# A graph layer on one core: x loaded 14 pairs ahead, first blocks of adj later, masks of two half steps formed while h is made

## The diff under test

SyncE loads the first 14 pairs of x, then one more after each store of a self term, and the blocks of half steps 0, 1 and (two of them) 2 after given pairs. ScalarE forms its masks of half step 0 two pairs earlier, and those of half step 3 behind the first copy of the sums. VectorE forms its masks of half steps 0 and 1 inside the pair loop, the transposes a pair later than the masks, with the low halves (`low_of_t`) ahead of them, and merges the first sums ahead of the last operands of half step 2. The waits that this order needs are added in `form` and `turn_other`.

```diff
--- before.py
+++ after.py
@@ -64,10 +64,17 @@
 A22, A11, A12, A21 = range(4)
 
 
-FORM_STEPS_S = {22: A12, 24: A21}
-FORM_STEPS_V = {26: A22, 28: A11}
+FORM_STEPS_S = {20: A12, 22: A21}
+FORM_STEPS_V = {23: A22, 25: A11}
+TURN_STEPS_V = {24: A22, 26: A11}
 TURN_STEPS = {30: (A12, A21)}
 DIFFERENCE_STEP = 31
+
+NEXT_STEPS_V = {27: A22, 28: A11}
+
+X_AHEAD = 14
+LOAD_STEPS = {12: A12, 14: A21, 16: A22, 18: A11}
+NEXT_LOADS = {21: (1, A12), 23: (1, A21), 24: (1, A22), 26: (1, A11), 28: (2, A22), 29: (2, A11)}
 
 ACT_NORMS_FIRST, DVE_NORMS_FIRST = (0, 1), ()
 ACT_NORMS, DVE_NORMS = (0,), (1,)
@@ -270,26 +277,26 @@
             load_x(3)
             sp.dma_start(b_cols, b_cols_in[:, :]).then_inc(b_loaded, DONE)
             sp.dma_start(bc_row, b_comb.rearrange("(a n) -> a n", a=1).partition_broadcast(P)).then_inc(b_loaded, DONE)
-            for j in range(4, LATE):
+            for j in range(4, X_AHEAD):
                 load_x(j)
-            for j in range(PAIRS - 2, PAIRS):
-                load_x(j)
-            load_step(0)
 
             sp.wait_ge(c_ready, 1)
             sp.wait_ge(w_product, 2)
-            for j in range(LATE, PAIRS - 2):
-                load_x(j)
             for j in range(PAIRS):
                 store_own(j)
-                for b in [b for steps in (FORM_STEPS_S, FORM_STEPS_V) for at, b in steps.items() if at + 1 == j]:
-                    load_block(1, b)
+                if j + X_AHEAD < PAIRS:
+                    load_x(j + X_AHEAD)
+                if j in LOAD_STEPS:
+                    load_block(0, LOAD_STEPS[j])
+                if j in NEXT_LOADS:
+                    load_block(*NEXT_LOADS[j])
 
             sp.wait_ge(projected, PAIRS)
             for n in range(RING):
                 sp.wait_ge(own_stored[n], len(range(n, PAIRS, RING)) * DONE)
-            load_step(2)
             load_again(0)
+            load_block(2, A12)
+            load_block(2, A21)
             load_step(3)
             load_again(1)
             for r in range(PAIRS):
@@ -444,10 +451,12 @@
                 act.wait_ge(product_done, 7 * (2 * r + 2))
                 act.activation(prod_b[:, 2, :], banks[:, M1, P:D], ACT.Copy).then_inc(low_copied, 1)
 
-            for i in range(1, 4):
-                form_both(i)
+            form_both(1)
+            form_both(2)
             for r in range(PAIRS):
                 copy_low_a(r)
+                if r == 0:
+                    form_both(3)
                 copy_low_b(r)
                 for i in (2 * r + 4, 2 * r + 5):
                     if i < STEPS:
@@ -589,6 +598,8 @@
 
             def form(i, b):
                 dve.wait_ge(stage_full[b], (i + 1) * DONE)
+                if i >= 1:
+                    dve.wait_ge(turned_v, 2 * (i - 1) + 1 + (b == A11))
                 dve.tensor_scalar(mask[:, b, :], stage[:, b, :], 0.0, float(MINUS_ONE_BYTE),
                                   ALU.is_gt, ALU.mult).then_inc(formed_v, 1)
 
@@ -602,6 +613,8 @@
 
             def turn_other(i, b):
                 dve.wait_ge(formed_s, 2 * i + 1 + (b == A21))
+                if i >= 1:
+                    dve.wait_ge(operand_ready, 3 * (i - 1) + 2)
                 dve.transpose(turned[:, b - A12, :], mask[:, b, :].bitcast(U32)).then_inc(turned_s, 1)
 
             def differences(i):
@@ -716,29 +729,35 @@
                 for p in STATS_AHEAD.get(j, (j + 9,)):
                     if p < PAIRS:
                         stats_of(p)
+                if j >= 3:
+                    low_of_t(j - 3)
                 if j in FORM_STEPS_V:
                     form(0, FORM_STEPS_V[j])
-                    turn_own(0, FORM_STEPS_V[j])
+                if j in TURN_STEPS_V:
+                    turn_own(0, TURN_STEPS_V[j])
+                if j in NEXT_STEPS_V:
+                    form(1, NEXT_STEPS_V[j])
                 if j in TURN_STEPS:
                     dve.wait_ge(h_turned, PAIRS)
                     for b in TURN_STEPS[j]:
                         turn_other(0, b)
                 if j == DIFFERENCE_STEP:
                     differences(0)
-                if j >= 3:
-                    low_of_t(j - 3)
 
             for n in range(RING):
                 dve.wait_ge(own_stored[n], len(range(n, PAIRS, RING)) * DONE)
             dve.wait_ge(combined, PAIRS)
-            for i in range(1, 3):
-                make_first(i)
-                make_second(i)
-                make_third(i)
+            dve.wait_ge(t_low, 2 * PAIRS)
+            make_second(1)
+            make_third(1)
+            make_first(2)
+            make_second(2)
             for r in range(PAIRS):
                 i = 2 * r + 3
                 merge_a(r)
                 outer_sums(r)
+                if r == 0:
+                    make_third(2)
                 if i < STEPS:
                     form(i, A22)
                 add_bias(r)
```

## What the kernel has to compute

```python
h = jnp.maximum(_layernorm(x, axis=-1), 0.0)        # x: 8192 x 256 float32
mask = (adj > 0).astype(h.dtype)                    # adj: 8192 x 8192 int32, 0 or 1
deg = jnp.sum(mask, axis=1, keepdims=True)
agg = mask @ h / jnp.maximum(deg, 1.0)
combined = jnp.concatenate([h @ W_self + b_self, agg @ W_nb + b_nb], axis=-1)
out = x + relu(combined @ W_comb + b_comb)
```

## Where the time went without the edit

| | us |
|---|---|
| median of 3 runs | 941.41 (941.06 to 942.09) |
| the profiled execution, its own time | 939.12 |
| its span in the trace | 937.3 |
| TensorE matmul busy | 898.5 (96%) |
| VectorE busy | 769.4 (82%) |
| ScalarE busy | 389.8 (42%) |
| GpSimd busy | 98.3 (10%) |

### Profiler output for the unedited kernel

The page is one execution under the profiler, slowest core; times in us unless marked ns, Lnnn a source line. Parts: engine busy times, 40 slices in busy tenths (PEclk is TensorE's granted clock), DMA queues, the critical chain, the costliest instruction groups (busy, mean ns, idle before and its releaser), DMA issues.

```text
span 937.3 us, 18648 instructions
## 1 busy us (share of the span) xinstructions
PE 898.5 (96%) x7704; PEld 756.5 (81%) x7704; DVE 769.4 (82%) x1316; ACT 389.8 (42%) x391; POOL 98.3 (10%) x164
## 2 busy tenths in 40 slices
PE   7599997899999999999999999999999999999997
PEld 4254456788888888888888888888888888888886
DVE  6499897888888888888888888888888888888883
ACT  5488964333333333333333333333333333333320
POOL 4498870000000000000000000000000000000000
PEclk9899999899999999999999999999999999999999
DMA  9822358999999999999999999999999999999950
GB/s 327 317 80 79 113 208 320 394 392 385 384 371 374 376 371 380 387 386 366 380 371 377 364 377 379 365 367 386 377 356 379 371 376 379 371 376 374 388 215 12
DMA packets 65460, 312.78 MB, mean 334 GB/s; under 512 B 6880, under 2 KB 16224, under 8 KB 32608
## 3 DMA queue, kind: packets, MB, share of 16 engines
q1 hardware_dynamic: 65376, 311.59, 84.2%
HBM read 294.78 MB, written 16.78 MB: 332 GB/s over the span
## 4 chain that ended last, share of the span: by engine, by line
PE 82%; DVE 9%; DMA 4%; ACT 3%; issue 2%; POOL 1%; SPq 0%; POOLq 0%; ACTq 0%; DVEq 0%
PE banks L538 82%; DMA stage<-in_adj_dram 2%; DMA out_dram<-operands 2%; DVE t L581 2%; DVE xh L568 2%; DVE few L554 2%; DVE t L562 1%; ACT mask L400 1%; DVE t L578 1%; PE banks L493 1%; DVE few L557 0%; DMA t<-in_L_gnn_W_comb_dram 0%; ACT operands L384 0%; ACT t L394 0%; DVE mask L592 0%
## 5 line engine op out<-in xcount | busy, mean ns | idle before, releaser
L538 PE MATMUL banks<-t,operands 128*128 128x257 f16 x7168 | 788.9, 273 | 9.5 <-DVE work L642 8.8
L538 PEld LDWEIGHTS banks<-t,operands 128*128 128x128 fp8e4 x7168 | 699.2, 98 | 99.3 <-issue 9.0
L400 ACT ACTIVATE mask<-stage,few 128x2048 fp8e4<-128x2048 int32 x128 | 252.6, 1999 | 301.4 <-DVE turned L605 253.8
L592 DVE TENSOR_SCALAR mask<-stage 128x2048 uint8<-128x2048 int32 x128 | 154.1, 1225 | 5.8 <-DMA stage<-in_adj_dram 5.8
L642 DVE TENSOR_TENSOR work<-banks,work 128x512 f32<-128x512 f32 x32 | 22.1, 692 | 113.1 <-ACT work L439 113.1
L484 PE MATMUL banks<-t,xh 128*128 128x512 f16 x384 | 90.0, 384 | 0.7 <-DVE xh L568 0.7
L619 DVE TENSOR_TENSOR operands<-turned,operands 128x1024 uint32<-128x1024 uint32 x64 | 78.4, 1225 | 8.8 <-DVE turned L605 0.5
L601 DVE STREAM_TRANSPOSE operands<-mask 128x512 uint32<-128x512 uint32 x128 | 83.1, 687 | 0.1
L605 DVE STREAM_TRANSPOSE turned<-mask 128x512 uint32<-128x512 uint32 x128 | 81.9, 678 | 0.0
L621 DVE TENSOR_TENSOR operands<-turned,operands 128x1024 uint32<-128x1024 uint32 x64 | 78.5, 1226 | 0.0
L484 PEld LDWEIGHTS banks<-t,xh 128*128 128x128 f16 x384 | 37.6, 98 | 41.6 <-issue 2.2
(11 more groups left out here) (50 smaller groups left out, 363.9 us busy)
## 6 DMA issues: line engine op xcount, KB each, us to landing
stage<-in_adj_dram SPq DMA_DIRECT2D x256, 1024.0 KB, 7.9
out_dram<-operands SPq DMA_DIRECT2D x32, 256.0 KB, 2.4
xh<-in_x_dram SPq DMA_DIRECT2D x32, 256.0 KB, 9.2
own<-out_dram SPq DMA_DIRECT2D x32, 256.0 KB, 10.1
out_dram<-xh SPq DMA_DIRECT2D x32, 256.0 KB, 4.0
t<-in_x_dram SPq DMA_DIRECT2D x30, 256.0 KB, 7.6
t<-in_L_gnn_W_comb_dram SPq DMA_DIRECT2D x2, 256.0 KB, 4.8
turned<-in_x_dram SPq DMA_DIRECT2D x2, 256.0 KB, 9.9
```

The costliest lines, as they stand in the source:

```text
L400: act.activation(mask[:, b, :].bitcast(FP8), stage[:, b, :], ACT.Sigmoid, bias=steep, scale=STEEP, saturate=False).then_inc(formed_s, 1)
L538: mm = pe.matmul(banks[:, n, 0:width], bytes_of[:, c, :, s], t16[:, KQ * h + SUB * c + s, n, 0:width], start=(h == 0 and c == 0 and s == 0 ...
L592: dve.tensor_scalar(mask[:, b, :], stage[:, b, :], 0.0, float(MINUS_ONE_BYTE), ALU.is_gt, ALU.mult).then_inc(formed_v, 1)
```

## Forecast, written ahead of the run

Before the long product stage VectorE was taken to set the pace, with TensorE waiting; 11.9 + 8.8 + 0.8 + 1.0 - 2.4 = 20.1 us off 941.4 gave 921.3 us, 8 times in 10 between 916.5 and 928.0.

## On the chip

Change in run time: -2.4%.

The kernel after takes 919.35 us (918.97 to 919.61, 4 runs); the kernel before, timed beside it, 941.47 us (4 runs). The ratio is 0.9764, with a 95% interval of 0.9747 to 0.9781: 22.1 us less. The profiled executions took 939.12 and 918.97 us, with spans of 937.3 and 917.2 us, so a trace of each can account for 20.1 us of it.

What follows compares the result with a forecast made beforehand.

Steps and rivals of the forecast that it cites:

- the sum: Whole kernel: 11.9 + 8.8 + 0.8 + 1.0 - 2.4 = 20.1 us less than 941.4 us.
- The standstill of 11.9 us in the pair loop: Pair loop: the fourth eviction waits 12.72 us for a store behind loads; VectorE's 11.92 us idle would go, 11.9 us less.
- Two masks more in the loop: Pair loop: two added VectorE masks, 1.21 us each (1.75 us in a crowded spot), would lengthen the path by 2.4 us.
- The 8.8 and 0.8 us in TensorE: After the loop: TensorE's waits for the first merge (8.8 us) and half step 1's first transposed mask (0.8 us) would go.
- The low clock: Behind TensorE's wait: 2.00 us busy at clock 0.50 would run at full clock, 1.0 us less.
- The other side: Pair loop: ten blocks among stores each stop the eviction ring some 2.7 us, 27 us in all, giving 948 us; slower: 0.04.

## Review

### Why the prediction was right, and which of its steps were not

921.3 us were predicted, between 916.5 and 928.0; 919.35 were measured. The gain has two causes: the first stores no longer stand behind loads (with the new load order of x and half step 0 alone the kernel took 928.90 us beside 942.29 of the kernel before), and TensorE no longer stands before half steps 1 and 2 (with the new masks, order of sums and loads of half steps 1 and 2, but the old loads of x and half step 0, it took 931.80 us). In the traces of before and after, the first product starts 10.66 us earlier, TensorE's waits before half steps shrink by 7.81 us, and the rest of the span by 1.63 us: 20.1 us in all. The two gains measured alone, 13.4 and 10.5 us, add up to 23.9 beside 22.1 for the whole; by the traced spans to 17.0 beside 20.1.

- **That the sum came out at 20.1 us is luck.** Forecast and traces agree to 0.1 us, but no term does. The start of the first product was to come 9.5 us earlier (11.9 less 2.4 for two masks), and it came 10.66 earlier; the waits were to shrink by 9.6 us and shrank by 7.81; the low clock was to give 1.0 us and the rest of the span gave 1.63. The errors of +1.2, -1.8 and +0.6 us cancel.

- **The standstill of 11.9 us in the pair loop would go: right.** With the new load order alone the first product came at 122.25 us instead of 133.53, so 11.28 us. The prediction named x and adj together; the split is 2.90 us for x and 9.98 us for the first 4 MB of adj, by the kernel that kept adj late and loaded x all at once (first product at 125.77 us; 122.87 with neither ahead, 135.75 with both; starts that should be equal differ by up to 1 us). That a store waits for what was issued ahead of it on its queue is shown by the median from issue to landing of 2.4 us beside a longest one of 16.5 us before (3.0 us after, both in the first 60 us). The Trainium skill, "DMA: Bandwidth & Descriptors", section "Queues, rings and completion order", says that descriptors of one ring are consumed in ring order; the trace agrees, with these two numbers.

- **Two masks more in the loop would cost 2.4 us: mis-sized, they cost 0.8.** From the start of the fourth eviction to the first product it is 94.53 us with the new load order alone, 95.80 with the whole change, and 94.99 with the whole change less these two masks (and less two loads of half step 2 in the loop). So the two masks take 0.8 us, and the rest of the new order 0.5. The prediction charged both in full to the way to the first product. But the second starts at 115.78 us, when TensorE is already in the last projections, which run up to the first product at 122.87 us without a break, as the chain of the kernel after shows (start, duration, what):

```profile
115.25 7.78 PE banks L493 x36
```

VectorE's waits for ScalarE in the loop fell from 3.5 to 1.3 us, but they are 1.3 us without the two masks too; so it is the new order that took them away, and not the masks that filled them.

- **The 8.8 and 0.8 us in TensorE would go: right but for 1.73 us.** They went (9.54 us), and 1.73 us came back before half step 4, where ScalarE's second copy still stands behind the masks of half step 5. The prediction named two remedies, the copy of the sums ahead of the masks of half step 3, and masks and loads inside the loop, and gave neither a price of its own. With the old order of copy and merge put back and all else kept, the wait was 2.66 us, and the kernel took 922.62 us. With the new order kept, but the masks of half step 1 and two blocks of half step 2 after the loop, the waits were 0.60 and 3.97 us, and it took 923.41 us. So the wait of 8.78 us was a chain, and it begins at the queue. The chain of the kernel before (start, duration, what):

```profile
154.43 10.19 DMA stage<-in_adj_dram
164.64 2.00 ACT mask L400
166.64 0.50 ACT work L439
```

The blocks of half steps 2 and 3 were asked for only after the loop and came one behind the other on a queue with no time to spare (DMA share 1.03, 434 GB/s from 160 to 165 us); ScalarE's last mask of half step 3 waited for its block, the copy stood behind that mask, and the merge and TensorE behind the copy. The prediction gave the masks ahead of the copy as the reason, which is the last link; that these masks wait for blocks asked for late it did not say. Breaking the chain at either end takes away more than half of the waits: they are 10.72 us with the new load order of x and half step 0 alone, 2.66 or 4.57 us with one remedy, and 1.73 us with both. (The kernels with one remedy keep the rest of the change too, and they issue the first block after the loop at 132.31 and 131.39 us, where that with the load order alone does so at 133.65; against the whole change each differs in one remedy only.)

- **The low clock would go, 1.0 us: right, mis-sized.** The rest of the span, that is all but the time up to the first product and the waits before half steps, is 794.2, 794.5 and 794.3 us in the three kernels whose traces have a stretch at 0.50 behind the wait (before, with the new load order alone, and with the old order of copy and merge put back) and 792.6 to 793.3 us in the four without: 1.6 us or so. The prediction counted one stretch of 5 us, 2.00 us of work at 0.50, and left out the next of the kernel before, 5.00 us at 0.89, which by the same reckoning is some 0.5 us more:

```profile
170.00:175.00 5.00, 5.00 (x42) 4.18 (x41) 4.75 (x10) 0.00 (x0) 0.00 (x0) 0.89 1.00 424
```

The Trainium skill, "TensorE: Matmul & The Clock Gate", section "Part 1: The HAM clock gate", says that the clock has two states, 1.2 and 2.4 GHz, and that activity releases the throttle; the trace agrees: 0.50 while TensorE sets in after its wait of 8.78 us, and 1.00 from 175 us on.

- **The other side, stores held back by the ten blocks issued among them: it did not come.** The stores do land later, 2.7 us after issue in the median and 6.2 at most in the kernel after, beside 2.4 us in the median before; but no eviction of the kernel after waits for a store.

- **The rest of the gap to the prediction is not in the traces.** The terms measured add up to 20.1 us, and so do the profiled executions (939.12 less 918.97). The medians differ by 22.1 us, since the profiled execution of before was 2.3 us under its median and that of after 0.4 us. What makes an execution of before vary by this was not looked into.

### What to carry to other kernels

Where stores free a small ring and share a queue with loads, issue ahead of them only the loads that will be needed soon: here 4 MB that nobody read before 102 us stood ahead of stores issued from 24 us on, and cost some 10 us. Where an engine in the middle of a chain also makes operands for later steps, look at what its copy stands behind and at what that waits for in turn: here a wait that the trace names after VectorE's merge began with blocks asked for late. Such a chain can be cut at several links, and the cuts do not add. When work is added to the engine that paces a loop, ask first whether that engine still sets the pace where the work is put: here two masks of 1.21 us cost 0.8 us together.

### What the runs showed that was not expected

The granted clock does not follow the length of a wait alone. With the old order of copy and merge put back, TensorE waited 2.66 us, and the granted clock then fell to 0.50 (from 152 to 154 us, TensorE being at work again since 150.96). With the new order kept but the masks of half step 1 and two blocks of half step 2 late, it waited 3.97 us, up to 177.65, and the clock stayed at 1.00 in each stretch:

```profile
174.00:176.00 2.00, 0.00 (x0) 0.00 (x0) 0.04 (x1) 1.71 (x1) 0.00 (x0) 1.00 0.99 416
176.00:178.00 2.00, 0.35 (x4) 0.35 (x5) 1.12 (x5) 1.22 (x4) 0.00 (x0) 1.00 1.04 419
178.00:180.00 2.00, 2.00 (x21) 1.77 (x19) 2.00 (x5) 0.00 (x0) 0.00 (x0) 1.00 1.03 423
```

In both kernels TensorE had been at work for some 25 us before the wait (24.75 us, and 148.40 to 173.68 us with a pause of 0.2 us in it). What decides is not settled by these runs. A wait of a few microseconds was thus followed by a low clock worth some 1.6 us in one kernel, and by none in the other.
